# Causal masks of windowed attention scores: written into PSUM by ScalarE instead of added by two matmuls per tile

## The chip, the cores and the metric

One NeuronCore of a Trainium2 chip runs the kernel; the other cores are idle. The metric is device microseconds (us) of one execution. Engines are named as in the profile: PE is TensorE (matmuls), PEld its weight loads, DVE is VectorE, ACT is ScalarE, POOL is GpSimd, and SP issues most of the DMAs.

## The reference, cut to what matters

The input is 32 sequences of 256 tokens with 128 channels. A feed-forward block, windowed attention with 16 heads, and a second feed-forward block are each added to the input:

```
x = x + 0.5 * ffn(layernorm(x))
x = x + attn(layernorm(x))
x = x + 0.5 * ffn(layernorm(x))

attn: xn = rms_norm(x) * gamma;  q, k, v = split(xn @ W_qkv)      # 16 heads of 64
      blocks of 32 tokens; a query sees its own block and the one before it (64 keys)
      diff = 32 + qi - kj
      mask = (diff >= 0) & (diff <= 32) & (the key exists)
      attn = softmax(where(mask, q @ k.T / 8, -1e9))
      out = (attn @ v) * sigmoid(xn @ W_gates + b_gates);  return out @ W_out
ffn:  r = sigmoid(xr @ W_r); k = relu(xk @ W_k)**2; return r * (k @ W_v)
      # xr and xk mix x with the token before it
```

So in its own block a query sees the keys up to itself, and in the block before it the keys from its own position on. The first block of a sequence has no block before it.

## The kernel before, in words

The 8192 tokens are cut into 16 groups of 512, a group into four tiles of 128 tokens, and a tile into four windows of 32. The program is a software pipeline over steps `s` (with the group `g` that it stands for); every engine has a function `slot` for one step, and a step has four quarters, `q` = 0 to 3. A step does the attention of group `s`, one tile per quarter, and beside it the first feed-forward block of groups `s+2` and `s+3` and the second one of groups `s-1` and `s-2`. Ten of the steps run as a hardware loop of five rounds with two steps each. The order of work on each engine is the written order of the code; engines meet only at semaphores.

The query and key weights are folded ahead of time into one 128x128 matrix per head (`fold_qk`, a high and a low part), as are the value and output weights (`fold_vo`). For each head `t` is the folded weight times the normalised tokens `zT`, and a score is a row of `zT` times `t`.

The scores `S` of one tile fill two PSUM banks, 0 and 1: bank `i=0` has the keys of a window itself, bank `i=1` those of the window before. The 128 partitions are 4 windows x 32 keys, the 512 columns 16 heads x 32 queries. Banks 2 to 5 (`prod(0)` to `prod(3)`) hold first four heads of `t` and then the four value products of a tile. Banks 6 and 7 are taken in turn by the uses listed in `WORK`; each use waits (`take`) until the one before it on that bank was read.

PE does in one quarter, in this order:

1. `scores` of the next tile: it waits for the exponentials of the tile before (`s_exp`), adds the masks with two bf16 matmuls (L349, one per bank: 32 rows of `mask_bf` times a 32x32 identity repeated for every head, `start=True`), and then the scores with eight fp32 matmuls on top (L357, `start=False`).
2. The softmax denominators of this tile, spread over the partitions (L402, the use `F` of bank 6 or 7).
3. The output projection of the tile before, 16 matmuls from `U` (L408, the use `out`). It first waits for the evacuations of `U` (`s_uev`).
4. The maxima of the next tile, subtracted from `S` by two matmuls (L415).
5. Folded queries of four heads (L367, L368, L369), each evacuated by ACT to `t` (L508).
6. Early feed-forward units (`units(q, False)`).
7. `products`, the value products of this tile, 24 matmuls into banks 2 to 5 (L384 and L390).
8. Late feed-forward units (`units(q, True)`): in quarter 0 a matmul pair (L290), in quarters 1 and 3 four matmuls each (L297), in quarter 2 the gates (L314) and a transpose (L283).

ACT does in one quarter: normalisations (L471, in quarters 2 and 3); the fp16 part `P_hi` of the probabilities (L500); the two exponentials of `S` into `P` (L504); four evacuations to `t` (L508); one or two feed-forward reads of banks 6 and 7 (`zT` in quarter 2, tanh L488 in quarter 1, L477 and relu L482 in quarter 3); then it waits for the value products (`s_u`) and evacuates them to `U` in four writes (L521); last come the late reads (relu L482 in quarter 0, L477, L530 and L532 in quarter 2, and tanh L488 in quarter 3, which frees bank 7 for the `out` of the next quarter 0).

DVE does the maxima of the next tile (L647 to L656) from `S`, scales `P` (L710), makes `P_lo` (L721), adds the projection to `x` (L730), and sums the next tile's probabilities into the denominators (L666 to L678). In quarter 1 the statistics of the layer norms (L590 to L641) run between these.

Of the kernel before, what the change touches and what calls it, by code (L numbers as in the profile page):

```python
# [5 lines left out]
TOKENS, DIM, HEADS, HEAD_DIM = 8192, 128, 16, 64  # L6
SEQ, WINDOW = 256, 32
# [7 lines left out]
EPS = 1e-5  # L15
NEG = -1e30

C_IDENT, C_EYE, C_MASK, C_BLOCK, C_SEL, C_END = 0, 128, 160, 416, 544, 560


WORK = [(0, "F"), (0, "out"), (0, "v1"), (0, "k2"),
# [6 lines left out]
def constants():  # L28

    p = np.arange(128)  # L30
    c = np.zeros((128, C_END), np.float32)
    c[:, C_IDENT:C_IDENT + 128] = np.eye(128)
    c[:, C_EYE:C_EYE + 32] = (p[:, None] % 32) == np.arange(32)[None]


    query, key, own = p[:, None] % 32, p[None] % 32, p[:, None] < 32
    seen = np.where(own, key <= query, key >= query)
    c[:, C_MASK:C_MASK + 128] = np.where(seen, 0.0, NEG)
    c[:, C_MASK + 128:C_MASK + 256] = np.where(seen & (own | (p[None] >= 32)), 0.0, NEG)
    c[:, C_BLOCK:C_BLOCK + 128] = (p[:, None] // 32) == (p[None] // 32)  # L40
    c[:, C_SEL:C_SEL + HEADS] = (p[:, None] % HEADS) == np.arange(HEADS)[None]
    return c


def macaron(nc, x_in, gamma, w_qkv, w_gates, b_gates, w_out, w_r, w_k, w_v, mu_r, mu_k, consts, out):
# [8 lines left out]
    with ctx:  # L54
# [3 lines left out]
        def sem(name):  # L58
            return ctx.enter_context(nc.semaphore(name))

        cst = sb("cst", [128, C_END])
        ident = cst[:, C_IDENT:C_IDENT + 128]
        sel = cst[:, C_SEL:C_SEL + HEADS].unsqueeze(2).to_broadcast([128, HEADS, WINDOW])
        eye_bf = sb("eye_bf", [128, 32], bf16)
        mask_bf = sb("mask_bf", [128, 2, 128], bf16)
# [59 lines left out]
        S = ps[:, 0:2, :]  # L125
# [8 lines left out]
            sem(n) for n in ("s_const", "s_ffn_weights", "s_weights", "s_load0", "s_load1", "s_loadrest"))  # L134
        s_pad, s_scaled, s_tr, s_trc = (sem(n) for n in ("s_pad", "s_scaled", "s_tr", "s_trc"))
        s_fold, s_foldhi, s_foldlo, s_foldvo = (sem(n) for n in ("s_fold", "s_foldhi", "s_foldlo", "s_foldvo"))
        s_scores, s_shiftrows, s_shift, s_exp = (sem(n) for n in ("s_scores", "s_shiftrows", "s_shift", "s_exp"))
        s_frows, s_factor, s_pn, s_phi, s_plo = (sem(n) for n in ("s_frows", "s_factor", "s_pn", "s_phi", "s_plo"))
        s_u, s_uev, s_t, s_tev, s_out, s_outadd = (sem(n) for n in ("s_u", "s_uev", "s_t", "s_tev", "s_out", "s_outadd"))
        s_z, s_zTp, s_zT, s_zsplit, s_zhi, s_zlo, s_zk = (  # L140
# [8 lines left out]
        def group(s):  # L149
            return 0 <= s < GROUPS  # L150

        def scored(s, q):

            return 0 <= QUADS * s + q + 1 < QUADS * GROUPS
# [56 lines left out]
        def _(pe):  # L211
# [58 lines left out]
            def slot(g, s):  # L270
# [69 lines left out]
                def scores(q):  # L340
                    nq = (q + 1) % 4
                    own = cur if q < 3 else nxt
                    quad = QUADS * g + q + 1
                    if not (s == -1 and q == 3):
                        pe.wait_ge(s_exp, 2 * quad)
                    for i in range(2):
                        rows = slice(32 * i, 32 * i + 32)
                        every_head = eye_bf[rows, :].unsqueeze(1).to_broadcast([32, HEADS, 32])
                        mm(S[:, i, :], mask_bf[rows, int(nq % 2 == 0), :], every_head, start=True, stop=False,  # L349
                           skip_group_check=True)  # L350
                    if q == 3:
                        pe.wait_ge(s_tev, HEADS * (g + 2))
                    for i in range(2):
                        for j in range(4):
                            b = 4 * nq + j
                            keys = 32 * (b + 1 - i)
                            op = mm(S[32 * j:32 * j + 32, i, :], zT[own][:, keys:keys + 32],  # L357
                                    t[own][:, :, 32 * b:32 * b + 32], start=False, stop=True, skip_group_check=True)
                        op.then_inc(s_scores, 1)
# [70 lines left out]
        def _(act):  # L430
# [31 lines left out]
            def slot(g, s):  # L462
                cur, nxt = s % 2, (s + 1) % 2

                def normalise(which, dst, gg, done):
                    act.wait_ge(s_stat, g + 1 - FIRST)
                    act.activation(act_pause[:, which:which + 1], cst[:, 0:1], ACT.Copy)
                    for i in range(TILES):
                        c = TILES * which + i
                        rows = x[:, bass.ds(TILES * gg + i, 1), :]  # L470
                        op = act.activation(dst[:, i:i + 1, :], rows, ACT.Identity, scale=nscale[:, c:c + 1],  # L471
                                            bias=nbias[:, c:c + 1])
                    op.then_inc(done, 1)

                def turned(q, kind, layer, gg):
                    act.wait_ge(s_yTp[layer], gg + 1)
                    act.activation(yT[layer][:, :, 1:], work(q, kind).rearrange("p (b n) -> p b n", b=2),  # L477
                                   ACT.Copy).then_inc(s_yT[layer], 1)

                def relu(q, kind, layer, gg):  # L480
                    act.wait_ge(s_kp[layer], gg + 1)
                    act.activation(kact[layer][:, :], work(q, kind), ACT.Relu).then_inc(s_relu[layer], 1)  # L482

                def tanh(q, kind, layer, gg, first):
                    if not first:
                        act.wait_ge(s_x[layer], gg)
                    act.wait_ge(s_rp[layer], gg + 1)
                    act.activation(tanh_r[layer][:, :], work(q, kind), ACT.Tanh, scale=0.5).then_inc(s_th[layer], 1)  # L488

                for q in range(QUADS):  # L490
                    quad = QUADS * g + q
                    if q == 2 and group(s + 2):
                        normalise(2, z, g + 2, s_z)
                    if q == 2 and group(s + 3):
                        normalise(0, y[0], g + 3, s_y[0])
                    if q == 3 and group(s - 1):
                        normalise(1, y[1], g - 1, s_y[1])
                    if group(s):
                        act.wait_ge(s_pn, quad + 1)
                        act.activation(P_hi[:, :, :], P[q % 2][:, :, :], ACT.Copy).then_inc(s_phi, 1)  # L500
                    if scored(s, q):
                        for i in range(2):
                            act.wait_ge(s_shift, 2 * quad + 3 + i)
                            act.activation(P[(q + 1) % 2][:, i, :], S[:, i, :], ACT.Exp).then_inc(s_exp, 1)  # L504
                    ahead, heads = heads_of(s, q)
                    for j, h in enumerate(heads):
                        act.wait_ge(s_t, HEADS * (g + ahead) + h + 1)
                        act.activation(t[(s + ahead) % 2][:, h, :], prod(j), ACT.Copy).then_inc(s_tev, 1)  # L508
                    if q == 2 and group(s + 2):
                        act.wait_ge(s_zTp, g + 3)  # L510
                        act.activation(zT[cur][:, WINDOW:], work(2, "zT"), ACT.Copy).then_inc(s_zT, 1)
                    if q == 1 and group(s - 2):
                        tanh(1, "r2", 1, g - 2, s == 2)
                    if q == 3 and group(s - 1):
                        turned(3, "T2", 1, g - 1)
                    if q == 3 and group(s + 3):
                        relu(3, "k1", 0, g + 3)
                    if group(s):
                        act.wait_ge(s_u, quad + 1)
                        for b in range(4):  # L520
                            act.activation(U[:, :, b, :], prod(b).rearrange("p (h q) -> p h q", q=WINDOW),  # L521
                                           ACT.Copy).then_inc(s_uev, 1)
                    if q == 0 and group(s - 2):
                        relu(0, "k2", 1, g - 2)
                    if q == 2 and group(s + 3):
                        turned(2, "T1", 0, g + 3)
                    if q == 2 and group(s + 2):
                        if s > -2:
                            act.wait_ge(s_zk, 48 * (g + 2))
                        act.activation(z_parts[:, :, 0, :], z[:, :, :], ACT.Copy).then_inc(s_zhi, 1)  # L530
                        act.wait_ge(s_g, g + 3)
                        act.activation(gate[cur][:, :, :], gate[cur][:, :, :], ACT.Exp, scale=-1.0).then_inc(s_gexp, 1)  # L532
                    if q == 3 and group(s + 3):
                        tanh(3, "r1", 0, g + 3, s == -3)
                    if (s, q) == (-3, 3):
                        copy_transposes()
                    if (s, q) == (-2, 0):
                        copy_folded()
# [287 lines left out]
```

## Time and profile before

| | |
|---|---|
| three timed runs | 928.6, 932.42 and 932.59 us, median 932.42 |
| the profiled execution | 927.41 us, of which the trace spans 925.6 |
| PE busy | 850.6 us, 92% of the span, 6683 matmuls |
| DVE busy | 724.3 us, 78% |
| ACT busy | 559.1 us, 60% |
| POOL busy | 116.5 us, 13% |

A busy share is a mean over stretches with different limits, and PE's matmuls overlap one another, so that 92% does not mean that nothing waits. The chain of waits, followed back from the last instruction, tells which work set the end: at each step it goes to what released an instruction, or to the instruction before it on its engine.

### The profile page before, as it was taken

To read this page: it belongs to the slowest core of one execution; us is meant where nothing else is said; L and a number is where in the kernel's file an instruction comes from. 1 tells how busy PE (TensorE), PEld (TensorE's weight loads), DVE (VectorE), ACT (ScalarE), POOL (GpSimd) and SP (SyncE) were. 2 spreads that over 40 slices of the span, in tenths; PEclk is the share of its full clock that TensorE was granted. 3 is DMA by queue.
4 is the path that set the end of the run, shared out by engine and by line. 5 is a ranking of instruction groups with operands and counts; after the bars stand their busy time and mean duration, and the time that the engine had idled before them with its cause. 6 is when DMAs were issued, how large, how long until landed. Compare 5 with 4: busy or idle time off the path is not lost.

```text
span 925.6 us, 19122 instructions
## 1 busy us (share of the span) xinstructions
PE 850.6 (92%) x6683; PEld 598.8 (65%) x6683; DVE 724.3 (78%) x2116; ACT 559.1 (60%) x1105; POOL 116.5 (13%) x132
## 2 busy tenths in 40 slices
PE   3577999999999999999999999999999999999964
PEld 2554676667765776677666666766677667766553
DVE  3337888888887888788888888878888888887962
ACT  2564656667575666757585666757666675655442
POOL 0110000111111111111211111111101111101012
PEclk9789999999999999999999999999999999999997
DMA  9100000000000000000000000000000000000000
GB/s 263 32 23 22 2 23 2 23 2 13 23 12 26 12 24 12 25 2 12 23 12 25 12 24 1 13 24 13 23 13 24 13 23 1 13 23 12 2 12 23
DMA packets 18755, 20.45 MB, mean 22 GB/s; under 512 B 1888, under 2 KB 13024, under 8 KB 18528
## 3 DMA queue, kind: packets, MB, share of 16 engines
q1 hardware_dynamic: 17936, 19.10, 6.6%
q8 instruction: 63, 1.03, 0.5%
q14 instruction: 36, 0.29, 0.1%
q10 hardware_dynamic: 720, 0.02, 0.0%
HBM read 6.79 MB, written 4.19 MB: 12 GB/s over the span
## 4 chain that ended last, share of the span: by engine, by line
PE 55%; DVE 25%; ACT 9%; issue 9%; DMA 1%; DVEq 0%; POOL 0%; SPq 0%; ACTq 0%; POOLq 0%
PE ps L408 13%; PE ps L357 10%; PE ps L384 5%; DVE P L710 4%; DVE m_half L647 4%; PE ps L297 4%; ACT t L508 3%; PE ps L367 3%; PE ps L290 3%; PE ps L369 3%; PE ps L368 3%; ACT P_hi L500 3%; DVE d_half L666 2%; PE ps L390 2%; PE ps L314 2%
## 5 line engine op out<-in xcount | busy, mean ns | idle before, releaser
L408 PEld LDWEIGHTS ps<-fold_vo,U 128*128 128x128 f32 x2048 | 239.1, 193 | 9.5 <-issue 4.9
L408 PE MATMUL ps<-fold_vo,U 128*128 128x128 f32 x2048 | 241.5, 277 | 3.7 <-ACT U L521 2.2
L500 ACT ACTIVATE P_hi<-P 128x1024 f16<-128x1024 f32 x64 | 67.7, 1057 | 200.1 <-DVE P L710 200.1
L521 ACT ACTIVATE U<-ps 128x512 f32<-128x512 f32 x256 | 132.2, 603 | 73.2 <-PE ps L390 73.2
L508 ACT ACTIVATE t<-ps 128x512 f32<-128x512 f32 x256 | 145.0, 602 | 9.6 <-PE ps L369 1.4
L647 DVE TRANSPOSE_TENSOR_REDUCE m_half<-ps 128x16 f32<-128x512 f32 x128 | 89.6, 710 | 71.9 <-PE ps L357 65.3
L357 PE MATMUL ps<-t,zT 128*32 128x512 f32 x1024 | 124.8, 606 | 0.0
L721 DVE TENSOR_TENSOR P_lo<-P,P_hi 128x1024 f16<-128x1024 f32 x64 | 78.0, 1219 | 39.7 <-ACT P_hi L500 39.7
L367 PE MATMUL ps<-zT_hi,fold_qk_lo 128*128 128x512 f32 x256 | 101.4, 396 | 0.0
L369 PE MATMUL ps<-zT_hi,fold_qk_hi 128*128 128x512 f32 x256 | 100.7, 393 | 0.0
L368 PE MATMUL ps<-zT_lo,fold_qk_hi 128*128 128x512 f32 x256 | 100.0, 391 | 0.0
L666 DVE TRANSPOSE_TENSOR_REDUCE d_half<-P 128x16 f32<-128x512 f32 x128 | 83.0, 686 | 0.0
L710 DVE TENSOR_TENSOR P<-P,ps 128x1024 f32<-128x1024 f32 x64 | 77.6, 1213 | 0.6 <-PE ps L402 0.6
L504 ACT ACTIVATE P<-ps 128x512 f32<-128x512 f32 x128 | 68.3, 585 | 5.7 <-PE ps L415 5.7
L772 POOL TENSOR_TENSOR xk<-yT 128x512 f32<-128x512 f32 x32 | 38.6, 1207 | 261.3 <-ACT yT L477 261.3
L357 PEld LDWEIGHTS ps<-t,zT 128*32 128x32 f32 x1024 | 26.9, 110 | 55.1 <-issue 55.1
L384 PE MATMUL ps<-P_hi,z_own 32*128 32x512 f16 x512 | 50.1, 379 | 11.9 <-ACT t L508 10.8
L678 DVE TENSOR_TENSOR factor_rows<-cst,f_turned 128x512 fp32r<-128x512 f32 x64 | 54.5, 852 | 1.7
L777 POOL TENSOR_TENSOR kact<-kact 128x512 f32<-128x512 f32 x32 | 33.3, 1039 | 179.1 <-ACT kact L482 179.1
L369 PEld LDWEIGHTS ps<-zT_hi,fold_qk_hi 128*128 128x128 f32 x256 | 48.3, 189 | 11.2
L368 PEld LDWEIGHTS ps<-zT_lo,fold_qk_hi 128*128 128x128 f32 x256 | 48.4, 189 | 10.9
L367 PEld LDWEIGHTS ps<-zT_hi,fold_qk_lo 128*128 128x128 f32 x256 | 48.3, 189 | 10.4
(95 smaller groups left out, 1205.6 us busy)
## 6 DMA issues: line engine op xcount, KB each, us to landing
z_own<-z_parts SPq DMA_DIRECT2D x16, 256.0 KB, 2.4
out_dram<-x SPq DMA_DIRECT2D x16, 256.0 KB, 2.3
z_prev<-z_parts SPq DMA_DIRECT2D x16, 192.0 KB, 2.5
t<-in_L_attn_W_qkv_dram SPq DMA_DIRECT2D x1, 1536.0 KB, 8.3
z_prev<-z_parts SPq DMA_DIRECT2D x16, 48.0 KB, 2.1
x<-in_L_attn_x_dram SPq DMA_DIRECT2D x2, 256.0 KB, 6.0
t<-in_L_attn_W_out_dram SPq DMA_DIRECT2D x1, 512.0 KB, 10.1
cst<-in_constants_dram SPq DMA_DIRECT2D x1, 280.0 KB, 5.0
```

The source lines that it names most:

```text
L357: op = mm(S[32 * j:32 * j + 32, i, :], zT[own][:, keys:keys + 32], t[own][:, :, 32 * b:32 * b + 32], start=False, stop=True, skip_group_ch ...
L367: mm(prod(j), fold_qk[1][:, h, :], zT_hi[:, :], start=True, stop=False)
L368: mm(prod(j), fold_qk[0][:, h, :], zT_lo[:, :], start=False, stop=False)
L369: mm(prod(j), fold_qk[0][:, h, :], zT_hi[:, :], start=False, stop=True).then_inc(s_t, 1)
L384: mm(prod(b), sides[i][r, q, low, :], P_hi[r, i, :], start=(low == 0 and i == 0), stop=False)
L408: op = mm(work(q, "out")[:, 0:128], U[:, h, :, :].rearrange("p b q -> p (b q)"), fold_vo[:, h, :], start=(h == 0), stop=(h == HEADS - 1))
L500: act.activation(P_hi[:, :, :], P[q % 2][:, :, :], ACT.Copy).then_inc(s_phi, 1)
L508: act.activation(t[(s + ahead) % 2][:, h, :], prod(j), ACT.Copy).then_inc(s_tev, 1)
L521: act.activation(U[:, :, b, :], prod(b).rearrange("p (h q) -> p h q", q=WINDOW), ACT.Copy).then_inc(s_uev, 1)
L647: op = dve.tensor_reduce(m_half[:, HEADS * i:HEADS * i + HEADS], S[:, i, :].rearrange("p (h n) -> p h n", n=32), AX.X, ALU.max, negate=Tru ...
L666: op = dve.tensor_reduce(d_half[:, HEADS * i:HEADS * i + HEADS], P[(q + 1) % 2][:, i, :].rearrange("p (h n) -> p h n", n=32), AX.X, ALU.ad ...
L710: dve.tensor_tensor(P[q % 2][:, :, :], P[q % 2][:, :, :], work(q, "F").unsqueeze(1).to_broadcast([128, 2, HQ]), ALU.mult).then_inc(s_pn, 1)
```

## The change

The two mask matmuls of a tile are taken out for all tiles but the first, and ACT writes the masks into banks 0 and 1 instead, as fp32. Their values come from 128 new columns of the constants (`cst`, 560 to 688 columns, 280 to 344 KB), read with a repeat over the 16 heads. The two writes stand in each quarter behind the evacuations of `t` and the early feed-forward reads, and in front of the wait for the value products. They wait until both exponentials of this tile have ended, and raise a new semaphore `s_mask`. PE's scores wait for `s_mask` instead of `s_exp`; all eight score matmuls accumulate onto what ACT wrote.

```diff
-C_IDENT, C_EYE, C_MASK, C_BLOCK, C_SEL, C_END = 0, 128, 160, 416, 544, 560
+C_IDENT, C_EYE, C_MASK, C_BLOCK, C_SEL, C_KEYS, C_END = 0, 128, 160, 416, 544, 560, 688
...
+    j, q = p[:, None] % 32, np.arange(32)[None]
+    after = p[:, None] >= 32
+    for k, half in enumerate((j <= q, j >= q, j <= q, (j >= q) & after)):
+        c[:, C_KEYS + 32 * k:C_KEYS + 32 * k + 32] = np.where(half, 0.0, NEG)
...
+        keys_seen = cst[:, C_KEYS:C_KEYS + 128].rearrange("p (f i q) -> p f i q", f=2, i=2)
...
                     quad = QUADS * g + q + 1
-                    if not (s == -1 and q == 3):
-                        pe.wait_ge(s_exp, 2 * quad)
-                    for i in range(2):
-                        rows = slice(32 * i, 32 * i + 32)
-                        every_head = eye_bf[rows, :].unsqueeze(1).to_broadcast([32, HEADS, 32])
-                        mm(S[:, i, :], mask_bf[rows, int(nq % 2 == 0), :], every_head, start=True, stop=False,
-                           skip_group_check=True)
+                    if (s, q) == (-1, 3):
+                        for i in range(2):
+                            rows = slice(32 * i, 32 * i + 32)
+                            every_head = eye_bf[rows, :].unsqueeze(1).to_broadcast([32, HEADS, 32])
+                            mm(S[:, i, :], mask_bf[rows, int(nq % 2 == 0), :], every_head, start=True, stop=False,
+                               skip_group_check=True)
+                    else:
+                        pe.wait_ge(s_mask, quad)
                     if q == 3:
                         pe.wait_ge(s_tev, HEADS * (g + 2))
...
                     if q == 3 and group(s + 3):
                         relu(3, "k1", 0, g + 3)
+                    if scored(s, q) and scored(s, q + 1):
+                        act.wait_ge(s_exp, 2 * quad + 4)
+                        for i in range(2):
+                            op = act.activation(S[:, i, :].rearrange("p (h n) -> p h n", n=WINDOW),
+                                                keys_seen[:, 1 - q % 2, i, :].unsqueeze(1).to_broadcast(
+                                                    [128, HEADS, WINDOW]), ACT.Copy)
+                        op.then_inc(s_mask, 1)
                     if group(s):
                         act.wait_ge(s_u, quad + 1)
```

## Rows read from the trace of the kernel before

**Rows 1.** The page: granted TensorE clock in 40 slices, and the chain by engine.

```profile
PEclk9789999999999999999999999999999999999997
...
PE 55%; DVE 25%; ACT 9%; issue 9%; DMA 1%; DVEq 0%; POOL 0%; SPq 0%; ACTq 0%; POOLq 0%
```

**Rows 2.** The chain in time, one step: start us, us, what.

```profile
443.93 0.32 PE ps L349 x2
...
456.69 0.32 PE ps L349 x2
457.01 1.90 PE ps L357 x16
458.93 0.73 DVE m_half L647
...
471.87 1.32 DVE m_half L647 x2
...
477.84 0.69 ACT t L508 x2
...
479.94 1.04 PE ps L384 x16
...
482.89 0.32 PE ps L349 x2
```

**Rows 3.** The chain again: mask pieces of the other sizes, first and last.

```profile
68.84 0.54 PE ps L349 x2
...
91.67 0.21 PE ps L349 x2
...
497.87 0.39 PE ps L349 x2
...
847.07 0.21 PE ps L349 x2
```

**Rows 4.** DVE in time, maxima of quarters 3, 0, 1: start, us, instruction, [idle before].

```profile
432.13 1.57 DVE L647 TRANSPOSE_TENSOR_REDUCE m_half<-ps 128x16 f32<-128x512 f32 x2 [1.35 <-PE ps L357]
...
445.32 1.58 DVE L647 TRANSPOSE_TENSOR_REDUCE m_half<-ps 128x16 f32<-128x512 f32 x2 [1.58 <-PE ps L357]
...
458.08 1.57 DVE L647 TRANSPOSE_TENSOR_REDUCE m_half<-ps 128x16 f32<-128x512 f32 x2 [0.65 <-PE ps L357]
```

**Rows 5.** ACT in time, around the evacuations of U in quarters 3, 0, 1, 2.

```profile
442.90 2.07 ACT L521 ACTIVATE U<-ps 128x512 f32<-128x512 f32 x4 [0.82 <-PE ps L390]
444.82 0.63 ACT L488 ACTIVATE tanh_r<-ps 128x512 f32<-128x512 f32 x1
...
455.69 2.06 ACT L521 ACTIVATE U<-ps 128x512 f32<-128x512 f32 x4 [1.72 <-PE ps L390]
...
468.44 2.06 ACT L521 ACTIVATE U<-ps 128x512 f32<-128x512 f32 x4 [0.76 <-PE ps L390]
471.38 0.20 ACT L467 ACTIVATE act_pause<-cst 128x1 f32<-128x1 f32 x1 [0.88 <-DVE nbias L641]
...
481.46 2.07 ACT L521 ACTIVATE U<-ps 128x512 f32<-128x512 f32 x4 [1.09 <-PE ps L390]
```

**Rows 6.** Weight loads of PE in time, start of quarter 0.

```profile
443.86 0.09 PEld L349 LDWEIGHTS ps<-eye_bf,mask_bf 32*128 32x128 bf16 x2
444.18 0.16 PEld L357 LDWEIGHTS ps<-t,zT 128*32 128x32 f32 x8 [0.23 <-issue]
...
446.14 0.98 PEld L408 LDWEIGHTS ps<-fold_vo,U 128*128 128x128 f32 x7
```

**Rows 7.** The page: groups of ACT instructions, xcount | busy us, mean ns | idle before.

```profile
L500 ACT ACTIVATE P_hi<-P 128x1024 f16<-128x1024 f32 x64 | 67.7, 1057 | 200.1 <-DVE P L710 200.1
L521 ACT ACTIVATE U<-ps 128x512 f32<-128x512 f32 x256 | 132.2, 603 | 73.2 <-PE ps L390 73.2
```

**Rows 8.** One line's instructions: duration ns min/median/max, first and last start.

```profile
L530 ACT ACTIVATE z_parts<-z x16: 621/663/664, 45.0 to 799.3; 128x512 f16<-128x512 f32 x16
```

**Rows 9.** The page: rate of the DMAs in 40 slices, and an issue (KB, us to landing).

```profile
GB/s 263 32 23 22 2 23 2 23 2 13 23 12 26 12 24 12 25 2 12 23 12 25 12 24 1 13 24 13 23 13 24 13 23 1 13 23 12 2 12 23
...
cst<-in_constants_dram SPq DMA_DIRECT2D x1, 280.0 KB, 5.0
```

More of the change, by code:

```diff
@@ L136, in macaron @@
         s_fold, s_foldhi, s_foldlo, s_foldvo = (sem(n) for n in ("s_fold", "s_foldhi", "s_foldlo", "s_foldvo"))
-        s_scores, s_shiftrows, s_shift, s_exp = (sem(n) for n in ("s_scores", "s_shiftrows", "s_shift", "s_exp"))
+        s_scores, s_shiftrows, s_shift, s_exp, s_mask = (
+            sem(n) for n in ("s_scores", "s_shiftrows", "s_shift", "s_exp", "s_mask"))
         s_frows, s_factor, s_pn, s_phi, s_plo = (sem(n) for n in ("s_frows", "s_factor", "s_pn", "s_phi", "s_plo"))
```

## Prediction

> **What bounds the kernel now.** I read the page first, then the chain of waits in order of time, and then single engines in time around the lines of the change. The page shows PE on 55% of the chain, DVE on 25% and ACT on 9%, at a granted clock of 0.9 or more but for the second, the third and the last slice [rows 1]. So no one engine bounds all of it, and the chain in time tells where which one does. The reader should see a pattern in it that repeats with every step [rows 2]: from the products of quarter 2 (at 479.94) PE runs without a stop through quarters 3, 0 and 1 to the second scores of quarter 1 (457.01 in the step before). There the chain leaves PE for the maxima of DVE (458.93) and stays with DVE, whose quarter 1 is the one with the statistics, over the next maxima (471.87) until ACT's evacuations of `t` (477.84) release the products of quarter 2. So the masks of quarters 3, 0 and 1 (482.89, 443.93, 456.69) are on the chain, and those of quarter 2 are not: there PE is early and waits for ACT anyway.
>
> **What the removed matmuls cost.** From the first mask matmul to the first score matmul it is 0.32 us [rows 2]. Over the whole trace the chain has 47 such pieces: 38 of 0.32, four of 0.39, four of 0.21 and the first one of 0.54 [rows 2, 3]. The first one is the pair that the change keeps. The 46 others add up to 38 x 0.32 + 4 x 0.39 + 4 x 0.21 = 14.6 us. Of the other 17 pairs I expect nothing, since they wait for DVE either way.
>
> Is a whole piece saved? The weight load of the scores starts 0.32 after that of the masks, with PE's loader idle for 0.23 in between [rows 6]. The least that the mask streams can be is the smallest piece, 0.21; the other 0.11 is then a gap at the change from 32-row to 32-column work. If the score matmuls had to pay that gap whatever runs ahead of them, the sum would be 46 x 0.21 = 9.7; at most it is 46 x 0.39 = 17.9. I take the pieces as they are, because a matmul with 128 rows then stands directly ahead of the 32-column work and the step in between is gone. On this the Trainium skill (TensorEngine Tiling (Array Packing), Key Properties) says that a change of tiling mode, not only of the tile, drains TensorE. By that rule the kernel before has three drains around the scores and the changed one two, so one goes with the masks; the trace's idle 0.23 ahead of the scores' weights agrees [rows 6]. By the rule the saving is 14.6, without it 9.7.
>
> **What ACT gets.** 63 pairs of writes of 128x512 fp32 from SBUF into PSUM. The trace has no ACT write to PSUM. The nearest rows are the evacuation of `U` of the same shape, 603 ns [rows 7], of which four follow one another in 2.06 [rows 5], so 0.49 more for each next one; and a write with its input in SBUF, 663 ns [rows 8]. A pair is then 1.09 from the first and 1.33 from the second without overlap; the far end is two instructions as long as the one of 1024 columns, 2 x 1057 ns = 2.11 [rows 7]. Below the evacuation nothing speaks for less than 1.0. I take 1.1, from the row of the same shape. The Trainium skill (PSUM — Partial Sum Buffer, Specifications) has ScalarE faster to PSUM than to SBUF; no row here shows it, and by it the pair would be at or under 1.1.
>
> Where does a pair lie? Ahead of `U` ACT sits idle for the value products: 0.82 in quarter 3, 1.72 in 0, 0.76 in 1 and 1.09 in 2 [rows 5]. So the pair is hidden whole in quarters 0 and 2, and pushes `U` by 0.3 in quarters 3 and 1. The self-wait for the exponentials is free, since four evacuations of `t` stand between. Behind `U` in quarter 1 ACT waits 0.88 for DVE's statistics [rows 5], which covers the 0.3.
>
> The new wait of PE for `s_mask`: ACT is free for the masks in quarter 3 from 442.90 - 0.82 = 442.08, so done by 443.2, and the scores come at 443.86 [rows 5, 6]: 0.7 to spare. In quarter 0 it is 455.69 - 1.72 + 1.1 = 455.1 against 456.69, in quarter 2 481.5 against 482.89 [rows 2, 5]. So the wait costs nothing up to a pair of 1.75.
>
> What is late next stands behind `U` in quarter 3: the tanh that frees bank 7 for the output projection of quarter 0. With `U` from 443.2 it ends at 443.2 + (444.82 - 442.90) + 0.63 = 445.75 [rows 5]. The projection's first weight load was at 446.14 [rows 6] and comes 0.32 earlier, at 445.82. That leaves under 0.1, about what a semaphore takes. Each 0.1 that the pair is longer costs 12 x 0.1 = 1.2 us: it counts in some 12 steps, all but the four whose piece is 0.39, where PE stands still ahead of the scores. At a pair of 1.33 that is 2.5. I charge 1 us, with 0 to 2.5 as its usual span and 12 at 2.11.
>
> DVE must not become the bound in the PE stretch: its maxima wait 1.35, 1.58 and 0.65 for the scores [rows 4]. Each quarter of PE gets 0.32 shorter, so the waits shrink to about 1.0, 1.3 and 0.3. All stay over zero, and the DVE stretch that begins in quarter 1 begins the full three pieces earlier.
>
> **The head.** The constants grow from 280 to 344 KB. At 263 GB/s in the first slice 64 KB take 0.25; in proportion to the landing of 5.0 us it would be 1.1; if the load is hidden, 0 [rows 9]. I take 0.3.
>
> **The sum.** 14.6 - 1.0 - 0.3 = 13.3 us. The profiled execution took 927.41, 1.8 of it outside the span, so its like would take 914.1. The median of the three runs is 932.42, 5.0 above the profiled execution; a change of 13.3 makes that 919.1. I predict 919 as the median, from the 932.42.
>
> **The rivals.**
> - *The pair is longer.* At 1.7 us the projection of quarter 0 waits 0.6 for tanh in 12 steps, 7 us of the gain: 926. For it speaks that no row shows such a write, and that its input repeats 32 columns 16 times; against it the rows of its shape, 603 and 663 ns.
> - *The gap stays with the scores.* Only the streams of 0.21 go: 9.7 - 1.3 = 8.4, so 924. For it speaks that the score weights load late in any case [rows 6]; against it that most pieces are 0.32 while 0.21 appears in four.
> - *DVE takes over.* If DVE's order in quarters 3 to 1 has less room than its waits show, two of the three pieces are lost; about 15 x 0.32 = 4.8 stay, less the 1.3, so 929. Its thin spot is the 0.65 of quarter 1 [rows 4]; against it stand the other two waits.
> - *Slower.* One mechanism: ACT, in order, writes the masks ahead of `U` and tanh, and the projection of quarter 0 waits for both. This eats the gain of 14.3 (after the head) once a pair passes 1.1 + 14.3 / 12 = 2.3 us; at 2.8 it costs 12 x 1.7 = 20.4 and the time is 932.4 + 6.1 = 938.5. It needs 1.4 us for one write, more than twice the row of its shape [rows 7].
>
> **How the numbers follow.** Forecast 0.67, longer pair 0.12, gap stays 0.09, DVE takes over 0.07, slower 0.05. A measurement of this kernel tells about 0.5% (4.7 us) from no change, so the bound is 927.8. The first three cases are below it, with 0.02 for their spread across it: faster 0.86. DVE's case and this 0.02 make no change 0.09. Slower is 0.05. The range goes from 912 (a gain of 16.6, near the pieces at their largest, from the lowest of the runs shown, 928.6) to 927, which takes in the first two rivals. The forecast alone spans 914 to 922.
>
> **What would show it.** Right: the chain has one mask piece left; the scores follow the late units without a new wait on ACT; the two ACT writes read about 0.6 each and end before the scores; `U` in quarters 3 and 1 starts about 0.3 later against the products; PE's quarters 3, 0 and 1 are each about 0.3 shorter; and the wait of DVE's maxima in quarter 1 is about 0.3. Wrong: PE idle ahead of the scores or of the projection of quarter 0 with ACT as releaser, or a longer gap between the late units and the scores' weights.

## The result, and the profile after

The changed kernel takes 916.02 us in the median of four runs (914.03 to 919.14), against 932.5 for the kernel before. The ratio is 0.984, with a 95% interval of 0.981 to 0.987, so it is 12 to 18 us faster. The forecast was 919 with a range of 912 to 927. The profiled executions stand 12.8 us apart: 914.63 us with a span of 912.8, against 927.41 and 925.6.

The page of the changed kernel: busy time of each engine, the chain by engine, the group of ACT's mask writes, and the queue that loads PE's instructions (packets, MB, share).

```profile
PE 832.1 (91%) x6557; PEld 592.7 (65%) x6557; DVE 728.4 (80%) x2116; ACT 617.7 (68%) x1231; POOL 116.5 (13%) x132
...
q8 instruction: 36, 0.59, 0.3%
...
PE 54%; DVE 25%; ACT 9%; issue 9%; DMA 1%; DVEq 0%; POOL 0%; SPq 0%; ACTq 0%; POOLq 0%
...
L531 ACT ACTIVATE ps<-cst 128x512 f32<-128x512 f32 x126 | 71.0, 610 | 0.0
```

PE has 126 matmuls less and ACT 126 writes more, of 610 ns each. The chain's shares are those of before [rows 1]: the change took a piece out of a pattern that stayed as it was. The chain in order of time shows it for one step (start us, us, what; the scores are now L367, the maxima L664, `t` L518, the products L394).

```profile
424.34 1.85 PE ps L367 x16
...
436.14 1.09 PE ps L305 x8
437.23 1.85 PE ps L367 x16
...
448.61 1.06 PE ps L298 x2
449.67 1.90 PE ps L367 x16
451.59 0.73 DVE m_half L664
...
464.85 1.32 DVE m_half L664 x2
...
470.82 0.68 ACT t L518 x2
...
472.93 1.04 PE ps L394 x16
```

Where two mask matmuls of 0.32 us stood between the late units and the scores [rows 2], the scores now follow at once. The table gives the time from one tile's first score matmul to the next tile's, the median of the 11 full steps between the second and the last steps of the pipeline. Each entry is worked out from differences of two starts in the trace. Two runs of the same code (the changed kernel and e1) agree in every column to 0.01 us, though single steps differ more: without the pauses named below, from 12.84 to 12.89 in the first column and from 13.73 to 13.92 in the fourth column of the changed kernel.

| from quarter to quarter, us | 3 to 0 | 0 to 1 | 1 to 2 | 2 to 3 | step |
|---|---|---|---|---|---|
| before | 13.19 | 12.76 | 12.79 | 13.41 | 52.15 |
| changed | 12.87 | 12.44 | 12.47 | 13.75 | 51.53 |
| e2, small square | 12.87 | 12.43 | 12.47 | 13.34 | 51.11 |
| e3, held back | 12.87 | 12.44 | 12.46 | 13.25 | 51.02 |
| e5, before with small square | 13.20 | 12.76 | 12.79 | 13.33 | 52.08 |
| e6, small matmuls instead | 13.00 | 12.54 | 12.57 | 13.65 | 51.76 |
| e7, no masks | 12.87 | 12.44 | 12.46 | 13.75 | 51.52 |
| e8, twice the writes | 13.25 | 12.86 | 12.83 | 13.10 | 52.04 |

Three stretches lost 0.32 us. The first two are PE's, and their gain counts. The third and the fourth belong together: from the scores of quarter 1 to those of quarter 3 the chain is DVE's, and of the two mask pieces in it only that of quarter 3 was on the chain. So the two together should have lost 0.32; the fourth grew by 0.34, and together they went from 26.20 to 26.22. A step gained 0.62 and not 0.96.

In the 12.8 us the table's stretch has 10.7, the steps ahead of it 2.4 and those behind it 1.6, worked out from the same starts; the way to the second tile's scores took 1.3 us longer, and the rest after the last scores 0.6. Of the 10.7 the masks account for 11 x 0.62 = 6.8. The other 3.9 come from a thing that the forecast did not put into its sum, worth 4.2, less up to 0.17 that single steps behind a jump back lost in the fourth stretch: PE stood still at four places of the kernel before, and at one of the changed one. These are PE's waits for nothing that the profile shows, first ahead of the masks of the kernel before, then ahead of the scores of the changed one (total us, times, longest).

```profile
PE ps L349 <- issue: 6.7, 4, 1.9
```

```profile
PE ps L367 <- issue: 2.6, 1, 2.6
```

All four lie at a jump back of PE's loop, and so in every second stretch from quarter 3 to quarter 0 of the loop's ten steps: 15.20, 14.82, 15.05 and 14.65 us where the others take 13.19, and in the changed kernel a single 15.58 where the others take 12.87. That is 7.0 us against 2.7, so 4.2 of the gain. The queue of PE's instructions moved 63 packets before, as this line of the page shows, and 36 now:

```profile
q8 instruction: 63, 1.03, 0.5%
```

The other half of the reading is what ate 0.34 per step. First DVE of the changed kernel in quarter 1, then POOL in the same stretch, then both of the kernel before (start us, us, instruction, idle before).

```profile
449.73 0.68 DVE L710 SCALAR_TENSOR_TENSOR tanh_r<-tanh_r,ps 128x512 f32<-128x512 f32 x1
450.74 1.57 DVE L664 TRANSPOSE_TENSOR_REDUCE m_half<-ps 128x16 f32<-128x512 f32 x2 [0.33 <-PE ps L367]
452.34 0.59 DVE L668 TENSOR_TENSOR m_parts<-m_half 128x16 fp32r<-128x16 f32 x1
452.86 0.16 DVE L669 TENSOR_TENSOR m_full<-m_half 128x16 f32<-128x16 f32 x1
```

```profile
450.63 1.28 POOL L801 TENSOR_TENSOR x<-x,tanh_r 128x512 f32 x1
451.87 1.04 POOL L794 TENSOR_TENSOR kact<-kact 128x512 f32<-128x512 f32 x1
```

```profile
459.68 0.27 DVE L651 TENSOR_TENSOR m_parts<-m_half 128x16 fp32r<-128x16 f32 x1
```

```profile
458.88 1.04 POOL L777 TENSOR_TENSOR kact<-kact 128x512 f32<-128x512 f32 x1
```

DVE's `m_parts`, 16 columns from two inputs in SBUF, takes 0.59 us instead of 0.27 here (0.58 to 0.88 in the 11 steps). In quarters 0 and 3 it takes its usual 0.18, and in quarter 2 it takes 0.27 in both kernels, beside POOL's addition. In the rows above it ends when POOL's square ends (451.87 + 1.04 = 452.91). In the kernel before the square ended at 459.92, also inside `m_parts`, but only 0.1 too late. POOL's addition starts after DVE's `tanh_r` and the square follows it. In the step shown, DVE ends `tanh_r` 12.11 us after the start of its maxima of quarter 0 in both kernels, and the square ends 2.5 us behind that in both, so they do not come earlier with PE's shorter quarter. The maxima of quarter 1 do: their wait for the scores shrank from 0.65 [rows 4] to 0.33, as forecast, and what they gained went into the wait for the square.

### The profile page after: what moved, and what is told of

It reads as the page before. It is cut to its first block, busy times and chain, and to the rows that moved or that the text cites. A ratio compares the mean times of both kernels' runs of the same rounds, so it can differ in the third digit from the quotient of the medians.

```text
span 912.8 us, 18971 instructions
## 1 busy us (share of the span) xinstructions
PE 832.1 (91%) x6557; PEld 592.7 (65%) x6557; DVE 728.4 (80%) x2116; ACT 617.7 (68%) x1231; POOL 116.5 (13%) x132
## 4 chain that ended last, share of the span: by engine, by line
PE 54%; DVE 25%; ACT 9%; issue 9%; DMA 1%; DVEq 0%; POOL 0%; SPq 0%; ACTq 0%; POOLq 0%
PE ps L418 13%; PE ps L367 10%; PE ps L394 5%; DVE P L727 4%; DVE m_half L664 4%; PE ps L305 4%; ACT t L518 3%; PE ps L298 3%; PE ps L377 3%; PE ps L379 3%; PE ps L378 3%; ACT P_hi L510 3%; DVE d_half L683 2%; PE ps L400 2%; PE ps L322 2%
## 5 line engine op out<-in xcount | busy, mean ns | idle before, releaser
L518 ACT ACTIVATE t<-ps 128x512 f32<-128x512 f32 x256 | 142.5, 604 | 8.0 <-PE ps L379 1.4
L664 DVE TRANSPOSE_TENSOR_REDUCE m_half<-ps 128x16 f32<-128x512 f32 x128 | 89.3, 709 | 54.5 <-PE ps L367 48.4
L367 PE MATMUL ps<-t,zT 128*32 128x512 f32 x1024 | 124.8, 606 | 4.0 <-issue 2.6
L531 ACT ACTIVATE ps<-cst 128x512 f32<-128x512 f32 x126 | 71.0, 610 | 0.0
L367 PEld LDWEIGHTS ps<-t,zT 128*32 128x32 f32 x1024 | 26.9, 110 | 62.9 <-issue 57.2
L394 PE MATMUL ps<-P_hi,z_own 32*128 32x512 f16 x512 | 50.1, 379 | 11.9 <-ACT t L518 10.8
## 6 DMA issues: line engine op xcount, KB each, us to landing
t<-in_L_attn_W_out_dram SPq DMA_DIRECT2D x1, 512.0 KB, 10.7
```

Source lines behind the costliest of these rows:

```text
L394: mm(prod(b), sides[i][r, q, low, :], P_hi[r, i, :], start=(low == 0 and i == 0), stop=False)
L664: op = dve.tensor_reduce(m_half[:, HEADS * i:HEADS * i + HEADS], S[:, i, :].rearrange("p (h n) -> p h n", n=32), AX.X, ALU.max, negate=Tru ...
```

## The experiments

The kernel before was run beside each set; the ratios are to it.

**e1: the changed kernel again.**

> The changed kernel once more, as the reference of this set. Theory of the mask pieces alone: 0.984 of the kernel before, and the same four stretches of a step as in the profile after. Theory that the pauses of TensorE at the jumps of its loop are a matter of the program and not of chance: again one pause of about 2.6 us, at the end of the loop, and none at the four jumps back; the instruction queue of TensorE again moves 36 packets and not 63. Rival, that they come by chance: another number of pauses, up to four of 1.4 to 2.0 us, and 3 to 6 us more.

Measured: 916.79 us median, ratio 0.985 (0.9815 to 0.9884). The step is 51.54 us, the queue moved 36 packets again, and there is one pause again:

```profile
PE ps L367 <- issue: 2.6, 1, 2.6
```

But it lies at the first of the four jumps back (15.59 us), where the first profile had it at the last. My expectation called that place the end of the loop; it is a jump back in both. So there is one pause again and not four, but which jump has it is not fixed by the program (and e2, with the same PE code, has none). The span of this run is 918.0, 5.2 more than the first profile's, with the same step: it is in the start, where the second tile's scores came at 86.00 instead of 82.06, and after the last scores (1.5). From 70 to 80 us the granted clock was 0.50 here, the level of 1.2 GHz, and 0.78 in the first profile, where part of the stretch had 2.4 GHz; PE had been busy 3.6 and 3.9 us of the ten before (the rows of e1 and of the first profile: stretch, its length, busy us of PE, PEld, DVE, ACT and POOL, granted clock, DMA):

```profile
70.00:80.00 10.00, 7.68 (x29) 3.38 (x29) 5.59 (x13) 2.35 (x5) 1.04 (x1) 0.50 0.00 0
```

```profile
70.00:80.00 10.00, 7.69 (x34) 3.71 (x33) 6.65 (x16) 4.14 (x9) 1.04 (x1) 0.78 0.09 32
```

How much of the 3.9 us the lower clock makes is not shown. Such differences of the start are why totals below are read beside the steps.

**e2: the square cut to one column.**

```diff
-                    pool.tensor_tensor(kact[layer][:, :], kact[layer][:, :], kact[layer][:, :],
-                                       ALU.mult).then_inc(s_kact[layer], 1)
+                    part = kact[layer][:, 0:GROUP if layer == 0 else 1]
+                    pool.tensor_tensor(part, part, part, ALU.mult).then_inc(s_kact[layer], 1)
```

> The changed kernel with GpSimd's square of the second feed-forward block cut to one column (this leaves out the squaring of the other 511). Theory: in quarter 1 VectorE's first sum of the maxima (two inputs in SBUF) stands still until that square ends, which takes back 0.33 us of the three mask pieces of a step; with the square gone it is 0.18 instead of 0.59 us long and each of 11 or 12 full steps is 0.33 shorter: 3.6 to 4.0 us less than the changed kernel. Rival, that the last piece is lost to TensorE or ScalarE: no change, within 1 us.

Measured: 913.47 us median, ratio 0.9824 (0.9785 to 0.9864). The interval overlaps that of the changed kernel in e1, so the total alone shows nothing; the step does: 51.11, 0.42 less, all of it from quarter 2 to quarter 3 (13.34). `m_parts` in the same quarter:

```profile
452.13 0.18 DVE L668 TENSOR_TENSOR m_parts<-m_half 128x16 fp32r<-128x16 f32 x1
```

The block by the square is shown. It costs 0.41 rather than 0.33, as it takes all of the sum's delay away, also the 0.1 that the kernel before had. This run had the same PE code as the changed kernel and yet no pause at a jump back, and its queue moved fewer packets:

```profile
q8 instruction: 27, 0.44, 0.2%
```

**e3: POOL's work held back until the maxima are done.**

```diff
                 if group(s - 2):
+                    if scored(s, 1):
+                        pool.wait_ge(s_shiftrows, QUADS * g + 3)
                     square(1, g - 2)
+                    if scored(s, 2):
+                        pool.wait_ge(s_shiftrows, QUADS * g + 4)
                     add(1, g - 2)
```

> The changed kernel with GpSimd's square and addition of the second feed-forward block held back until VectorE has made the shift rows of quarters 1 and 2; nothing is left out. Theory of the blocked sum: both then lie beside the scaling of P, which has one input in SBUF; 0.33 us come back in quarter 1 and 0.1 in quarter 2, 0.43 x 12 = 5 us less than the changed kernel. Rival one (the sum is long for another reason): no change. Rival two (the held back square makes the value matmuls of quarter 1 late): slower than the changed kernel, with TensorE waiting for GpSimd.

Measured: 909.94 us median (908.69 to 910.9), ratio 0.9772 (0.975 to 0.9795), which lies below the interval of the changed kernel of the same set (0.9815 to 0.9884). The step is 51.02, so 0.09 more came back in quarter 2. The square now lies beside DVE's scaling of `P`, which has one input in SBUF and keeps its 1.22 us (POOL, then DVE):

```profile
456.42 1.04 POOL L794 TENSOR_TENSOR kact<-kact 128x512 f32<-128x512 f32 x1 [1.96 <-DVE shift_rows L673]
```

```profile
456.26 1.22 DVE L727 TENSOR_TENSOR P<-P,ps 128x1024 f32<-128x1024 f32 x1
```

PE waited no more for POOL than before. This kernel leaves nothing out and beats both.

**e4: the same, with the new constants loaded last.**

```diff
+        keys = sb("keys", [128, C_END - C_KEYS])
...
-            sp.dma_start(cst[:, :], consts).then_inc(s_const, 16)
+            sp.dma_start(cst[:, :], consts[:, 0:C_KEYS]).then_inc(s_const, 16)
...
+            sp.dma_start(keys[:, :], consts[:, C_KEYS:C_END]).then_inc(s_keys, 16)
```

> As the one before, and the 128 new columns of the constants loaded by a DMA of their own behind all other loads, into a tile of their own. Theory that the larger constants delay the start by 0.8 us: 0.8 us less than the one before, and the constants land in about 5.0 us again. Rival (the start moves from run to run by as much): the same time within 0.3 us.

Measured: 909.33 us median (907.61 to 916.11), ratio 0.9781 (0.9749 to 0.9812). The first scores came at 71.15 us against 71.61 in e3, but they came at 71.83 in the kernel of e5, which has the small constants, and the 280 KB landed in 6.4 us here against 6.5 for 344. What the larger constants cost is not settled; it is smaller than the start moves by itself.

**e5: the small square in the kernel before.** The edit is that of e2.

> The kernel before with GpSimd's square of the second feed-forward block cut to one column (this leaves out the squaring of the other 511). Theory of the blocked sum: there the square ended 0.1 us into VectorE's first sum of quarter 1 (0.27 instead of 0.18 us), so only 0.1 x 13 = 1.3 us come back, a third of what the same cut gives the changed kernel. Rival (the square costs the same in both): 3.6 to 4.0 us less. Four pauses of TensorE at the jumps of its loop and 63 packets of its instruction queue, as in the kernel before.

Measured: 930.77 us median, ratio 0.9992 (0.9973 to 1.0012). The step is 52.08, 0.07 less than before; 0.42 was the changed kernel's. The square is not dear by itself. The total did not move beyond its interval, which holds the expected 1.3 us as well. The four pauses (6.3 us) and the 63 packets are there.

**e6: two tiny matmuls where the masks stood.**

```diff
                         pe.wait_ge(s_mask, quad)
+                        for i in range(2):
+                            rows = slice(32 * i, 32 * i + 32)
+                            mm(S[:, i, 0:1], zero_bf[rows, :], eye_bf[rows, 0:1], start=False, stop=False,
+                               skip_group_check=True)
```

> The changed kernel with two matmuls of one column (zeros added to one column of each bank) per tile where the two mask matmuls stood, so that TensorE has as many instructions as in the kernel before. Theory that the length of TensorE's loop sets the pauses: pauses of 1.4 to 2.0 us at all four jumps back, none of 2.6 at the end, and about 63 packets of its instruction queue; some 4 us more than the changed kernel from that alone, and 46 x 0.1 to 0.2 = 5 to 9 us from the small matmuls themselves. Rival (chance, or the wait that stands first in the scores): at most one pause, 36 packets, and only the 5 to 9 us.

Measured: 924.06 us median, ratio 0.9917 (0.9897 to 0.9937). The queue moved 63 packets, and all four pauses are back:

```profile
PE ps L366 <- issue: 7.0, 4, 1.9
```

So the pauses came back with the number of PE's instructions, without the mask work. Each small pair costs 0.10 to 0.13 us in the three stretches, close to the 0.11 that the prediction called the gap; the run does not tell a gap at the change of shapes from the plain time of two more matmuls. The total is 7.3 over the median of e1 and not the 9 to 13 that the two theories add up to: of the 0.33 that the pairs add to a step, 0.10 comes back in the fourth stretch, where `m_parts` starts later and takes 0.48 instead of 0.59.

**e7: no masks at all.**

```diff
-                            op = mm(S[32 * j:32 * j + 32, i, :], zT[own][:, keys:keys + 32],
-                                    t[own][:, :, 32 * b:32 * b + 32], start=False, stop=True, skip_group_check=True)
+                            op = mm(S[32 * j:32 * j + 32, i, :], zT[own][:, keys:keys + 32],
+                                    t[own][:, :, 32 * b:32 * b + 32], start=True, stop=False, skip_group_check=True)
...
-                    if scored(s, q) and scored(s, q + 1):
-                        act.wait_ge(s_exp, 2 * quad + 4)
...
```

> The changed kernel without any masks, neither by TensorE nor by ScalarE (this leaves the masks out; the first score matmul of each column group resets its part of the bank). Theory that ScalarE's writes are hidden whole: within 1 us of the changed kernel, 0.6 of it at the first tile, where the first write is on the chain. Rival (the writes cost some of the gain by later evacuations): 3 us or more less than the changed kernel.

Measured: 922.44 us median, ratio 0.9907 (0.9874 to 0.994): slower than the changed kernel, though it does less. The total misses both expectations; the step does not. It is 51.52 against 51.53: ACT's writes cost nothing in a step. The total has two pauses instead of one and 45 packets, and beside the first profile a later end of the start and a longer tail (2.1 and 1.8 us; in e1, the changed kernel itself, they were 3.9 and 1.5):

```profile
PE ps L360 <- issue: 6.0, 2, 3.0
```

```profile
q8 instruction: 45, 0.74, 0.3%
```

PE's loop did not get shorter by this. Counted in the traces from one jump back to the next, instructions on registers and semaphores included, a round of it has 1745 instructions here and 1739 in the changed kernel, with the same 808 matmuls; it has 1771 in e6 and 1777 in the kernel before. The pauses are two here, one or none at 1739, and four at 1771 and 1777, so they go with the length of the loop in these runs. The loop begins earlier in the program in e7 and the changed kernel than in the other two, which no run separates from its length.

**e8: a second pair of ACT writes ahead of the masks.**

```diff
                         act.wait_ge(s_exp, 2 * quad + 4)
+                        for i in range(2):
+                            act.activation(spare[:, i, :].rearrange("p (h n) -> p h n", n=WINDOW),
+                                           keys_seen[:, 1 - q % 2, i, :].unsqueeze(1).to_broadcast(
+                                               [128, HEADS, WINDOW]), ACT.Copy)
```

> The changed kernel with a second pair of ScalarE writes of the same size (into a spare tile of SBUF) ahead of the masks, so 2.3 us instead of 1.1 in that place. Theory of what is late next: tanh of quarter 3 then frees bank 7 about 1.0 us too late for the output projection of quarter 0, the reads of quarters 0 and 2 hold up those of quarters 1 and 3 by about 0.25 and 0.5; some 1.8 x 13 = 23 us more than the changed kernel, so slower than the kernel before, with TensorE waiting for ScalarE ahead of the projection. Rival (ScalarE has room, at 68% busy): within 3 us of the changed kernel.

Measured: 927.47 us median, ratio 0.9954 (0.9931 to 0.9977). The direction was right and the price wrong: 11 us over e1, not 23. A full step is 0.51 longer, which makes 5.6 of the 11; the rest lies in the steps ahead and behind and in the start. PE's waits for ACT ahead of the scores, and for tanh ahead of the projection:

```profile
PE ps L368 <- ACT ps L536: 13.6, 34, 1.8
...
PE ps L419 <- ACT tanh_r L499: 2.4, 12, 0.2
```

The scores wait first, which makes the projection later too, and so tanh is only 0.2 late instead of 1.0. The third stretch lost 0.36 as well, but that one is not on the chain, and the fourth got 0.65 shorter. About half of this last is the third's loss, which DVE's stretch does not feel; for the rest `m_parts` of quarter 1 came later and met the square's last 0.1 only:

```profile
465.88 0.26 DVE L673 TENSOR_TENSOR m_parts<-m_half 128x16 fp32r<-128x16 f32 x1
```

**e9 to e11: the loop written out.** The two loops of five rounds (that of DVE counts its links) become one list of steps on every engine.

```diff
-            with engine.Fori(0, LOOPS) as it:
-                for k in range(2):
-                    slot(it * 2 + (LOOP_FROM + k), LOOP_FROM + k)
-            for s in range(LOOP_FROM + 2 * LOOPS, LAST + 1):
+            for s in range(LOOP_FROM, LAST + 1):
                 slot(s, s)
```

> The kernel before with the loop of five rounds written out on every engine, so that no engine jumps back. Theory that the four pauses of TensorE belong to its jumps: they are gone, 6.3 to 7.0 us less than the kernel before, and the stretch from quarter 3 to quarter 0 is 13.19 us in every step. Rival (the longer program has to be fetched and brings pauses of its own elsewhere): no less than the kernel before, with new pauses at other places.

Measured: 921.37 us median, ratio 0.9914 (0.99 to 0.9928), 8.1 us less than the kernel before beside it (929.51). Every stretch from quarter 3 to quarter 0 of the full steps takes 13.18 to 13.21 us, and no wait without a shown cause is left ahead of the masks. The queue moved 54 packets, spread over the whole run, and none of them has a pause beside it.

> The changed kernel with the loop written out. Theory: its one pause of 2.6 us is gone, so 2.6 us less than the changed kernel; beside the kernel before written out in the same way it shows what the masks alone are worth: 0.96 - 0.34 = 0.62 in each of some 12 full steps, 3 us more in the steps ahead and behind, less about 1.3 at the start: 8 to 10 us, where the two kernels with their loops are 12 to 18 apart. Rival (the pauses have no part in the difference): 12 to 18 us here too.

Measured: 911.89 us median, ratio 0.9817 (0.9802 to 0.9832). Beside e9 that is 9.5 us, 1.0% (0.9817 / 0.9914 = 0.990): what the change is worth where neither kernel pauses. It is within the 8 to 10 of the theory, and the interval worked out from the five runs of each, about 7.9 to 11.0, lies below the 12 to 18 with the loops. The two profiles stand 11.3 apart, 11.1 of it between the second and the last scores. That the changed kernel gained 2.6 by losing its pause is not shown by the totals: it was not run beside this one with its loop, and the intervals of the two ratios (0.9815 to 0.9884 in e1) overlap.

> The kernel with the held back GpSimd work and the late constants, with the loop written out. If the three causes add up: 2.6 us less than it has with its loop, so 906 to 908, and the fastest of all. Rival (straight code costs what the jumps did): no less than with the loop.

Measured: 908.28 us median, ratio 0.9769 (0.9755 to 0.9783). Its trace has no pause, and its stretch from the second to the last scores is 773.58 us against 775.57 in e4. That is 2.0 of the expected 2.6. The median is about 1 below that of e4 and above the expected 906 to 908, and the interval overlaps e3's and e4's, so neither the 2.6 us nor that it is the fastest is shown by the totals.

## Why the prediction was right, point by point

The time and the sign were right, and most of the mechanism. That 919 came so near to 916 is in part luck: two terms that are missing from the sum, each about 4 us, cancelled.

- *A piece is worth 0.32 and goes whole.* Right: three stretches got 0.32 shorter. The rival that the gap stays with the scores is out: a loss of 0.21 was its mark. The rule of the Trainium skill that a change of tiling mode drains TensorE (TensorEngine Tiling (Array Packing), Key Properties) agrees with this. What one such change costs by itself is not shown; the small pairs of e6, at 0.10 to 0.13, bring a change and two matmuls.
- *46 pieces add up to 14.6 us.* Wrong in quarter 1. The step that failed reads: "All stay over zero, and the DVE stretch that begins in quarter 1 begins the full three pieces earlier." The waits of the maxima did stay over zero, at 1.03, 1.26 and 0.33, but the very next instruction behind them is `m_parts`, for which POOL's square was next late. 0.34 of the 0.96 went there in each full step, 11 x 0.34 = 3.7 us; e2 and e3 show it by taking the square away. The profile before had the sign of it, an `m_parts` of 0.27 among others of 0.18. The Trainium skill (SBUF — State Buffer, Who interferes with whom) says that a VectorE instruction with two SBUF inputs blocks while a GpSimd instruction reads SBUF, if it starts second; the end of `m_parts` at the square's end agrees. The rival "DVE takes over" named the right engine and the thin spot, but not this cause.
- *ACT's pair takes 1.1 us and is hidden.* Right: 1.11 in the trace for two writes, 610 ns for one, and e7 prices it at 0.00 to 0.02 per step. (In e8, with both kinds beside each other, such a write took 603 ns to PSUM and 634 to SBUF in the mean.) No scores waited for `s_mask` in a full step.
- *1 us for tanh and bank 7.* It was 0, so the rivals of a longer pair and of a slower kernel are out: no projection of quarter 0 waits for it. `U` of quarter 3 came 0.16 behind the end of the products, where it had been 0.05 before and 0.3 more was forecast, and tanh ended 0.3 ahead of the projection, not under 0.1. By that 0.3 the limit is at a pair of about 1.4, an estimate; e8 shows only that it lies between a pair of 1.1 and one of 2.2, and that the wait for the masks comes first at the latter. (By its own price of 1.2 us for each 0.1, the prediction's 2.5 at a pair of 1.33 should read 2.8; nothing rests on it.)

These two excerpts are ACT and PE's loader in quarters 3 and 0 of the changed kernel; they answer to [rows 5, 6].

```profile
435.27 1.11 ACT L531 ACTIVATE ps<-cst 128x512 f32<-128x512 f32 x2
436.31 2.05 ACT L538 ACTIVATE U<-ps 128x512 f32<-128x512 f32 x4
438.21 0.63 ACT L498 ACTIVATE tanh_r<-ps 128x512 f32<-128x512 f32 x1
```

```profile
437.16 0.16 PEld L367 LDWEIGHTS ps<-t,zT 128*32 128x32 f32 x8
...
439.12 3.77 PEld L418 LDWEIGHTS ps<-fold_vo,U 128*128 128x128 f32 x32
```

The masks end at 436.38, 0.8 ahead of the scores' weights; tanh ends at 438.84, 0.3 ahead of the projection's.

- *0.3 for the start.* The profiles have 1.3: 0.8 until the first scores and 0.6 because the second tile's scores wait for the first masks of ACT, behind a relu. The second part repeats in every run of the changed kernel, as a wait of 0.8 for ACT, with another of 0.6 at the third last tile; the prediction looked for such waits in full steps only. The first part is not told apart from the start's own movement (e4).
- *Not in the sum: the pauses at PE's jumps back.* They stood in the profile of before, as a piece of 0.39 behind a gap in four steps, and were used only to say that tanh has room there. They went from four to one and gave 4.2 us. That they belong to the jumps is shown by e9, and that they do not belong to the mask work by e6. That PE waits there for its own instructions is borne out by the packets of its queue: in all ten profiles with the loop they are 27 and 9 more for each pause at a jump, so 27 with none, 36 with one, 45 with two and 63 with four. They also come when it pauses: in the first profile of the changed kernel none started between 270 and 590 us, over three jumps back without a pause; the next two started at 590.5 and 590.9, right behind the fourth jump, where PE then stood still from 592.04 to 594.67. The Trainium skill (Runtime: NRT & Kernel Launch, Instruction fetch mechanics) says that a taken branch whose target is not in the current window of two pages of instructions forces a fetch of the target before execution can go on. It also says that instructions are loaded in blocks of 16 KiB. The packets here are of that size (1.03 MB in 63). But a window of two such blocks is smaller than this loop, for which one pause brings nine, and three jumps back were taken without any; so more than two seem to have stayed loaded there, and the measurement does not bear that window out.

So 14.6, less 4 for the block, 1.3 for the start and 0.6 for the end, and 4.2 more for the pauses make 12.9, beside 13.3 forecast and 12.8 measured in the profiles. The median moved by 16.5, with an interval of 12 to 18; the pauses and the start's clock move from run to run, so more is not to be read from that difference.

## What to carry to other kernels

Where work is taken off one engine, each engine that is next late has to be followed beyond its first wait: here the wait kept its room and the block came in the instruction behind it, from an engine that no semaphore of the path names. Before moving such work, look for instructions that now and then last longer than their median, and see what ends when they do. And compare kernels by repeated stretches as well as by totals: pauses that come and go with the length of a loop were worth 4.2 of the 12.8 us here.

## What the runs showed of the hardware that was not expected

- DVE's 16-column sum of two SBUF inputs took 0.58 to 0.88 us instead of 0.18 beside a POOL instruction on SBUF, and 0.18 as soon as that one was short or elsewhere (e2, e3). The scaling of 1024 columns with one input in PSUM was not touched by the same POOL instruction (1.22 us in both).
- 126 matmuls fewer in 6683 took the pauses of PE's loop from four to one, and 126 tiny ones brought them back (e6). Each pause came with nine packets of 16 KiB on the queue of PE's instructions. Loops of 1771 and 1777 instructions a round had a pause at each of their four jumps, one of 1745 had two (e7), and one of 1739 had one in five of its profiles with that PE code and none in another (e2). So the number is not fixed by the code alone; what fixes it was not settled.
